# Two transformer blocks on one core: first loads reordered, maxima paced one bank per slot, other steps of the plan moved

## The edit

The constants of the plan move into a table `AT`. The clears of weight buffers get an order of their own, and the thin ones cover only the partitions past row 96. The remaining weights are loaded in two parts; context, k2, Wk, Wq_ca, Wk_ca and Wv_ca are loaded ahead of the plan, and their laying out becomes steps of ScalarE's list. The first two batches' self rows and projections, and the first batch's context and cross rows, get positions of their own. Maxima are placed backwards from the end of each chunk at one bank per slot (0.8 where the next chunk begins early). `settled` reorders ScalarE's and VectorE's lists: a step that empties a misc bank comes ahead of steps whose TensorE work comes behind the bank's next use. The diff, cut; most single positions of `AT` are left out, and the parts of SyncE, TensorE and ScalarE follow the plan.

```diff
+CLOSE = 0.8
+AT = {
...
+    "rows_self": 37,
+    "rows_self_by": 1.2,
+    "self": 54.8,
...
+    "kctx": 12.5,
+    "kctx_by": 2.8,
...
+    "rows_cross": 56,
+    "rows_cross0": 39,
+    "rows_cross_by": 2,
+    "vctx": 12,
+    "vctx_by": 3.8,
...
+    "ffa": 24.9,
+    "ffa_by": -0.99,
...
-            self.before_self(b, 20 * b - 48.8)
-            self.context(b, 20 * b + 10)
+            self.before_self(b, 20 * b - AT["self"] if b > 1 else (-40, -30.2)[b])
+            self.context(b, 20 * b - AT["context"] if b else -33)
...
+        self.act.append((-34, ("lay", "ctx")))
+        self.act.append((-22, ("lay", "late")))
...
-        self.sp.append((-33, ("weights",)))
+        self.sp.append((-39, ("weights", 0)))
+        self.sp.append((-12, ("weights", 1)))
...
+        for engine, empties in ((self.act, "A"), (self.dve, "D")):
+            engine[:] = self.settled(engine, empties)
...
+    def settled(self, engine, empties):
+        at = {step: i for i, step in enumerate(self.pe)}
+        banked = [s for s in self.pe if s[0] in EMPTIED_BY and not (s[0] == "ff2" and s[2] == 0)]
+        again = {s: at[banked[m + MISC_BANKS]] if m + MISC_BANKS < len(banked) else len(at) for m, s in enumerate(banked)}
+        due = [s for s in engine if s[0] in ("hi", "rest") or s in again]
+        due.sort(key=lambda s: again[self.made_by(s)])
+        done, order = set(), []
+        for step in engine:
+            seen = at.get(self.made_by(step), -1)
+            while due and again[self.made_by(due[0])] <= seen:
+                first = due.pop(0)
+                if first not in done:
+                    done.add(first)
+                    order.append(first)
+            if step not in done:
+                done.add(step)
+                order.append(step)
+        return order
...
-        until = None
+        ends, steps, latest = {}, {}, None
+        for c in reversed(range(len(self.chunks))):
+            f, b, groups = self.chunks[c]
+            end = self.first_slot[f.name, b] + GH * f.pairs * groups[0] - LEAD
+            ends[c] = end if latest is None else min(end, latest)
+            steps[c] = 1 if ends[c] == end else CLOSE
+            latest = ends[c] - steps[c] * f.fills * len(groups)
         for c, (f, b, groups) in enumerate(self.chunks):
-            begin = self.first_slot[f.name, b] + GH * f.pairs * groups[0]
-            parts = [key for key in self.fills if key[0] == c]
-            end = begin - LEAD
-            since = end - len(parts) if until is None else until
+            end, parts = ends[c], [key for key in self.fills if key[0] == c]
+            since = end - steps[c] * len(parts)
             for j, key in enumerate(parts):
-                at = since + (j - j % f.tiles + 0.5) * (end - since) / len(parts)
+                at = since + steps[c] * (j - j % f.tiles) + AT["mx"]
                 self.pe.append((at, ("MX", *key)))
...
-        self.pool.append((at + 10.5, ("bias", k, b)))
+        self.pool.append((max(at + AT["bias"], b + 2), ("bias", k, b)))
...
-        self.rows(SELF, b, 20 * b - 32, 0.6 if b == 0 else 1.5)
+        self.rows(SELF, b, 20 * b - AT["rows_self"] if b > 1 else (-28.4, -18.5)[b], AT["rows_self_by"] if b > 1 else 0.3)
...
-        self.rows(CROSS, b, begin - 48, 2)
+        self.rows(CROSS, b, begin - (AT["rows_cross"] if b else AT["rows_cross0"]), AT["rows_cross_by"] if b else 1)
...
-                    sp.wait_ge(cleared, len(CLEARED))
...
+                    if args[0] == 0:
+                        sp.wait_ge(cleared, CLEARED_NO["Wout"])
...
+                    else:
+                        sp.wait_ge(cleared, CLEARED_NO["ff1"])
+                        sp.dma_start(w_ff1[0:HALF, :, :], w["ff_w1"].rearrange("(c p) n -> p c n", c=2)).then_inc(w_rest, 16)
```

More of the change, by code:

```diff
@@ L102 @@
 REST_RING = 2
-CLEARED = ("hT0", "qk", "v1", "hT1", "q2", "Wq", "kctx", "hT2", "ctxT", "cakv", "v2", "Wv", "oT0", "oT1", "o1", "o2", "Wout", "ff1")
-CLEARED_AT = {"hT0": -60, "qk": -60, "v1": -60, "hT1": -46, "q2": -45, "Wq": -44.8, "kctx": -44.6}
+CLOSE = 0.8
+AT = {
+    "pv": 5.7,
+    "evt": 2.4,
+    "evc": 0.3,
+    "mx": 0.5,
+    "mx_read": 1,
+    "NM_dve": 1.6,
+    "MT_pe": 2.5,
+    "MT_act": 3.5,
+    "MD_sp": 3.5,
+    "ln": 5,
+    "rstd": 4,
+    "norm": 3,
+    "bias": 10.5,
+    "lnT": 1,
+    "hi": 1.5,
+    "rest": 2.3,
+    "low": 3,
+    "store": 6,
+    "plain": 1.3,
+    "qk0": 3.2,
+    "qk1": 5.4,
+    "v": 8.3,
+    "rows_self": 37,
+    "rows_self_by": 1.2,
+    "self": 54.8,
+    "context": 10,
+    "kctx": 12.5,
+    "kctx_by": 2.8,
+    "camq": 2.3,
+    "cakv": 5.5,
+    "rows_cross": 56,
[3 more added lines that the diff above has]
+    "vctx_by": 3.8,
+    "outT": 6.5,
+    "out": 8.7,
+    "lnT1": 15.5,
+    "q": 19.6,
+    "outTc": 6.5,
+    "outc": 8.7,
+    "lnT2": 15.5,
+    "ffg": 17.5,
+    "ffg_by": 2.4,
+    "ffa": 24.9,
+    "ffa_by": -0.99,
+    "gelu": 24.3,
+    "gate": 31,
+    "ff2": 34.5,
+    "ff2_by": 1,
+    "xT": 40,
+    "qt": 42.5,
+    "rows_cam": 36,
+    "rows_text0": 28.5,
+    "rows_text1": 20.8,
+    "rows_text2": 20.9,
+    "loadkv": 3.5,
+    "cv": 13.5,
+    "vtext": 3,
+    "vtext_by": 2,
+    "cam2T": 14.6,
+    "cam2q": 16,
+    "cam2_0": 19,
+    "cam2_1": 20.7,
+    "cam2_2": 22.2,
+    "cam2_3": 22.7,
+    "cam2_4": 23.7,
+    "cam2_5": 25.3,
+    "hsumT": 8.3,
+    "fin": 13.7,
+}
+CLEARED = ("hT0", "qk", "v1", "kctx", "cakv", "ctxT0", "hT1", "q2", "Wq", "o1", "o2", "Wout", "ff1", "ctxT1", "v2", "Wv", "hT2", "ctxT2", "oT0", "oT1")
+CLEARED_AT = dict(zip(CLEARED, (-60, -60, -60, -44, -43.9, -43.8, -43.7, -43.6, -43.5, -43.4, -43.3, -43.2, -34.9, -31, -30.9, -30.8, -30.7, -30.6, -25, -24.9)))
 CLEARED_NO = {name: i + 1 for i, name in enumerate(CLEARED)}
@@ L148, in __init__, with made_by @@
             engine[:] = [step for _, step in engine]
+        for engine, empties in ((self.act, "A"), (self.dve, "D")):
+            engine[:] = self.settled(engine, empties)
+    def made_by(self, step):
+        kind, args = step[0], step[1:]
+        if kind in ("hi", "rest"):
+            return args
+        if kind == "exp":
+            u, k = args
+            return "ST", u, k - k % self.units[u][0].tiles
+        if kind == "EVC":
+            f, b, _ = self.runs[args[0]]
+            return "PV", self.last_unit[f.name, b]
+        if kind == "gelu":
+            return "ffg", args[0], 2
+        if kind == "cam2":
+            return "cam2q", args[0]
+        return step
+    def settled(self, engine, empties):
[16 more added lines that the diff above has]
+        return order
     def attention(self):
@@ new lines, in attention @@
+            self.act.append((at + AT["evc"], ("EVC", w)))
+            self.pe.append((at + AT["evt"], ("EVT", w)))
+            self.dve.append((at + AT["evt"] + 1, ("EVT", w)))
+        ends, steps, latest = {}, {}, None
[5 more added lines that the diff above has]
+            latest = ends[c] - steps[c] * f.fills * len(groups)
@@ L170, in attention @@
                 self.pe.append((at, ("MX", *key)))
[L171 to L176, removed]
+                self.dve.append((at + AT["mx_read"] + 0.3 * (j % f.tiles), ("MX", *key)))
+            self.dve.append((end + AT["NM_dve"], ("NM", c)))
@@ L178, in norm @@
+            self.pe.append((end + AT["MT_pe"], ("MT", c)))
+            self.act.append((end + AT["MT_act"], ("MT", c)))
+            self.sp.append((end + AT["MD_sp"], ("MD", c)))
     def norm(self, k, b, at):
-        self.dve.append((at - 5, ("ln", k, b)))
-        self.pool.append((at - 4, ("rstd", k, b)))
-        self.pool.append((at - 3, ("norm", k, b)))
-        self.pool.append((at + 10.5, ("bias", k, b)))
+        self.dve.append((at - AT["ln"], ("ln", k, b)))
+        self.pool.append((at - AT["rstd"], ("rstd", k, b)))
@@ L183, in norm @@
+        self.pool.append((at - AT["norm"], ("norm", k, b)))
+        self.pool.append((max(at + AT["bias"], b + 2), ("bias", k, b)))
         self.pe.append((at, ("lnT", k, b)))
-        self.act.append((at + 1, ("lnT", k, b)))
+        self.act.append((at + AT["lnT"], ("lnT", k, b)))
     def split(self, at, *key):
         self.pe.append((at, key))
-        self.act.append((at + 1.5, ("hi", *key)))
-        self.dve.append((at + 2.3, ("rest", *key)))
-        self.pool.append((at + 3, ("low", *key)))
@@ L191, in split @@
-        self.sp.append((at + 6, ("store", *key)))
+        self.act.append((at + AT["hi"], ("hi", *key)))
+        self.dve.append((at + AT["rest"], ("rest", *key)))
+        self.pool.append((at + AT["low"], ("low", *key)))
+        self.sp.append((at + AT["store"], ("store", *key)))
     def plain(self, at, *key):
         self.pe.append((at, key))
-        (self.act if EMPTIED_BY[key[0]] == "A" else self.dve).append((at + 1.3, key))
+        (self.act if EMPTIED_BY[key[0]] == "A" else self.dve).append((at + AT["plain"], key))
@@ L204, in before_self @@
         self.norm(0, b, at)
```

(118 more changed lines are left out.)

95 lines of the change are left out of this document (39 added, 56 removed).

## The computation

```python
x = attn(ln(x), ln(x), q1, k1, v1, o1, heads=20) + x          # "self"
x = attn(ln(x), context, q2, k2, v2, o2, heads=20) + x        # "cross"
a, g = split(ln(x) @ ff_w1 + ff_b1)
x = (a * gelu(g)) @ ff_w2 + ff_b2 + x
hs   = mha(x @ Wq, enc @ Wk, enc @ Wv, heads=8)               # "text"; enc: first 508 context rows
ca_q = (ca^T @ Wq_ca)[picked rows]                            # ca: last 4 context rows
c1   = mha(ca_q, x, x, heads=8)                               # "cam"
c2   = mha(c1 @ Wq, ca @ Wk_ca, ca @ Wv_ca, heads=8)          # "cam2"
out  = (hs + c2) @ Wout + b_out + x
```

## The kernel as it stood

| | |
|---|---|
| median of 3 runs | 978.66 us (974.56 to 981.21) |
| profiled execution, own time | 981.94 us |
| its span in the profile | 980.1 us, mean granted TensorE clock 0.923 |
| busy: PE (matmul) | 787.8 us (80%) |
| busy: DVE (VectorE) | 585.1 us (60%) |
| busy: ACT (ScalarE) | 527.7 us (54%) |
| busy: POOL (GpSimd) | 261.9 us (27%) |
| chain that ended last | PE 62%, DVE 16%, "issue" 9%, ACT 5%, DMA 4% |

### Profiler output for the unedited kernel

The page is one execution under the profiler, slowest core; times in us unless marked ns, Lnnn a source line. Parts: engine busy times, 40 slices in busy tenths (PEclk is TensorE's granted clock), DMA queues, the critical chain, the costliest instruction groups (busy, mean ns, idle before and its releaser), DMA issues.

```text
span 980.1 us, 17755 instructions
## 1 busy us (share of the span) xinstructions
PE 787.8 (80%) x6664; PEld 439.5 (45%) x6664; DVE 585.1 (60%) x1223; ACT 527.7 (54%) x1068; POOL 261.9 (27%) x292
## 2 busy tenths in 40 slices
PE   3068888888758888988888888888888998888896
PEld 2034444444323332454544454545455665555464
DVE  5245665666537776557574747474726657666772
ACT  2015555655435565556666575757575655444554
POOL 4033445554313330112121211212222331111111
PEclk9556999999879997879999999999999999898999
DMA  2523323332241312111020202120142323333400
GB/s 69 117 79 84 99 70 108 113 100 72 69 115 38 101 52 72 31 31 52 12 68 6 53 29 52 31 52 1 50 119 72 109 68 99 103 105 113 116 29 15
DMA packets 65741, 67.97 MB, mean 69 GB/s; under 512 B 16084, under 2 KB 59736, under 8 KB 63928
## 3 DMA queue, kind: packets, MB, share of 16 engines
q1 hardware_dynamic: 65128, 66.53, 24.7%
q10 hardware_dynamic: 528, 0.31, 0.1%
HBM read 46.61 MB, written 19.78 MB: 68 GB/s over the span
## 4 chain that ended last, share of the span: by engine, by line
PE 62%; DVE 16%; issue 9%; ACT 5%; DMA 4%; POOL 2%; SPq 1%; POOLq 0%; DVEq 0%; ACTq 0%
PE o_bank L871 14%; PE mx_bank L817 10%; DVE neg_max L1110 10%; PE st_bank L846 8%; PE misc L757 8%; PE misc L654 4%; ACT probs L1034 3%; PE misc L661 3%; PE misc L680 3%; PE misc L765 3%; PE misc L712 3%; DVE rest L1086 3%; DMA qc_rows<-mT 2%; PE misc L734 2%; PE misc L647 2%
## 5 line engine op out<-in xcount | busy, mean ns | idle before, releaser
L1110 DVE TENSOR_REDUCE neg_max<-mx_bank 128x1 f32<-128x512 f32 (+3 forms) x640 | 411.4, 682 | 295.4 <-PE mx_bank L817 293.9
L1034 ACT ACTIVATE probs<-st_bank 128x512 f32<-128x512 f32 (+1 forms) x672 | 360.7, 573 | 259.8 <-PE st_bank L846 259.0
L817 PE MATMUL mx_bank<-k_rows,q_rows 48*128 48x256 bf16 (+2 forms) x768 | 183.4, 360 | 65.2 <-DVE neg_max L1110 51.7
L871 PE MATMUL o_bank<-probs,v_rows 128*32 128x256 f32 (+2 forms) x2688 | 186.6, 394 | 3.0 <-ACT probs L1034 2.1
L846 PE MATMUL st_bank<-q_rows,k_rows 50*128 50x256 bf16 (+1 forms) x1216 | 150.6, 282 | 17.2 <-ACT probs L1034 15.2
L817 PEld LDWEIGHTS mx_bank<-k_rows,q_rows 48*128 48x128 bf16 (+1 forms) x768 | 49.7, 98 | 156.0 <-DVE neg_max L1110 99.6
L871 PEld LDWEIGHTS o_bank<-probs,v_rows 128*32 128x32 f32 (+1 forms) x2688 | 78.0, 113 | 66.4 <-issue 33.5
L846 PEld LDWEIGHTS st_bank<-q_rows,k_rows 50*128 50x128 bf16 (+1 forms) x1216 | 60.2, 98 | 105.6 <-issue 54.5
L757 PE MATMUL misc<-hT,w_ff 128*128 128x256 f32 x320 | 77.1, 388 | 4.9 <-ACT hT L927 4.2
L757 PEld LDWEIGHTS misc<-hT,w_ff 128*128 128x128 f32 x320 | 58.3, 190 | 18.2 <-ACT hT L927 6.0
L1247 POOL CAST qk_parts<-rest 128x512 bf16<-128x512 f32 (+2 forms) x24 | 12.9, 536 | 179.0 <-DVE rest L1086 179.0
(11 more groups left out here) (129 smaller groups left out, 964.2 us busy)
## 6 DMA issues: line engine op xcount, KB each, us to landing
ctx_scr<-ff_buf SPq DMA_DIRECT2D x16, 384.0 KB, 2.6
k_rows<-ctx_scr SPq DMA_DIRECT2D x16, 240.0 KB
k_rows<-ctx_scr SPq DMA_DIRECT2D x24, 160.0 KB
kc_rows<-xT_scr SPq DMA_DIRECT2D x48, 80.0 KB
k_rows<-ctx_scr SPq DMA_DIRECT2D x8, 480.0 KB
qk_parts<-cakv_scr SPq DMA_DIRECT2D x8, 480.0 KB, 4.0
qk_scr<-qk_parts SPq DMA_DIRECT2D x16, 192.0 KB, 2.2
k_rows<-ctx_scr SPq DMA_DIRECT2D x8, 320.0 KB
```

Of the source, the lines that this page charges most:

```text
L817: last = nc.tensor.matmul(mx_bank[no % MX_BANKS][0:n_q, r * f.nk:(r + 1) * f.nk], q_of(f, b)[row:row + f.rows, slot, q0:q0 + n_q], k_of(f, ...
L871: last = nc.tensor.matmul(o_bank[HW * k:HW * (k + 1), half_of * f.nq:(half_of + 1) * f.nq], v_tile(f, b, kt, ks, GH * g + k), probs[0:ks, ...
L1034: nc.scalar.activation(probs[:, u % P_RING, k, 0:2 * f.nq], bank[:, 0:2 * f.nq], ACT.Exp, scale=f.scale).then_inc(exp_done, 1)
L1110: nc.vector.tensor_reduce(neg_max[c % 2][0:f.n_q, col:col + f.per_bank], mx_bank[no % MX_BANKS][0:f.n_q, 0:f.per_bank * f.nk].rearrange("p ...
```

## Expected

Bounds: the standstill at the start, then TensorE's small waits in its fixed order. Terms 22 + 20 + 8 = 50 us, from 978.66 to about 929 us; predicted 930 us, range 902 to 955.

## Timing with the edit

The edit saved 10.2% of the run time.

The kernel after takes 879.43 us (median; 877.78 to 879.91), against 978.95 us before (974.56 to 981.21). The ratio is 0.8985, with a 95% interval of 0.8952 to 0.9019: 99.5 us less. The spans of the profiled executions are 876.0 and 980.1 us, 104.1 us apart.

A forecast was written before the change was run, and what follows sets the result against it.

The forecast's parts named there:

- The start, 22 us: Kernel start: late weights out of the first rows' way, bias add moved back; first maxima some 22 us earlier.
- The maxima, 20 us: TensorE's 51.7 us of waits on VectorE's maxima: pairs every two slots save a third to a half, about 20.
- The rest, "8 us together": Earlier self rows and emptying banks in reuse order: most of 11.9 us, part of 16.0; 8 together, allowing for new waits.
- The 11.9 us for self rows: TensorE's one wait for rows; earlier rows for the self batches should remove most of it.
- The way to the other side: TensorE stands at steps with late data in all eight batches, losing 22 us and 10 more: about 990; slower 0.03.

## Looking back

### Why the prediction was right about the direction and saw half of the gain

The forecast was 930 us, 50 us less than before, from three terms: 22 for the start, 20 for the maxima, 8 for the rest. The kernel took 879.4 us, 99.5 less. The main cause of the outcome is what the third term held: the moved steps of the running batches gave about 42 us in the cross, cam and text stages. With the old pacing these stages took 635.6 us with the old positions and 594.0 with the new ones; with the new pacing they took 625.5 and 582.0. The start gave some 26 us, the self stage about 20 and the pacing some 11. In all of it TensorE, which holds most of the chain that ended last, stood still less: 192.3 us before and 98.7 after. Its matmuls also took 10.5 us less at a higher granted clock.

- **The start, 22 us: right.** The chain as read (weight loads that wait for the last memset, the first rows behind them, GpSimd's bias add waiting for a weight) was the hole. Moving only the weight loads and the bias adds in the old kernel gave 25.9 us (954.2 us; 17 to 33 by the interval), with the first maxima at 36.74 us instead of 61.75. That work put into the hole is work taken out of a later stage was said, but not counted.
- **The maxima, 20 us: right in the waits by luck, too large in time.** TensorE's waits on VectorE's maxima fell from 51.7 to 29.3 us, as forecast, but only half of that is the pacing. With the new pacing and the old positions they took 40.4 us, with the new positions and the old pacing 41.1. In time, the pacing gave 10 us from the cross stage on with the old positions, and 12 us with the new ones. With the old pacing put back alone into the new kernel it took 926.3 us, 46.9 more, which is not what the pacing gained: with the old positions of the self stage put back as well it took 898.5 us, only 19.1 more. The new self positions are no good with the old pacing. There VectorE's subtractions that empty the projection banks came behind maxima and statistics, TensorE stood up to 2.0 us, and four times it ran some 11 us at a mean granted clock of 0.53 to 0.55.
- **The rest, "8 us together": the step that failed.** It held the earlier rows and the emptying of banks, discounted for new waits to come. With the positions of the running batches put back the kernel took 931.3 us, 51.9 more than after. The term was priced from two waits of the stretch from 85 to 400 us. Nothing of the last 240 us was in it, though the table of waits had 15.9 us there, on the DMA that brings the cam attention's maxima. That DMA stood behind text rows in the sync engine's queue; putting back those row loads alone cost 13.3 us. Nor was it asked what room between maxima is worth where long projections stand in a bunch: putting back the cross values and the feed-forward alone cost 13.5 us, mostly in the cross stage.
- **The 11.9 us for self rows, in the same term,** came from another place than was read. A row load of the first cross batch held the queue for 16.0 us, with the self rows behind it. Putting that load back alone cost 7.5 us in the new kernel, where the self rows leave earlier and only stores come late. In the old order it was dearer. With the start alone changed the self stage took 253 us, with 11.6 us of this wait in it. With the old pacing and the old self positions, but these rows in their new place, it took 236 us, without the wait. That the rows account for all of the 17 us is not shown, since other steps of the first two batches were moved as well.
- **Whether the terms add up depends on the stage.** From the cross stage on they do: 10 us for the pacing alone and 42 for the positions alone, 54 for both. In the self stage they do not. It took 236 us with both old (and the first cross rows new), 243 with the new pacing alone, 271 with the new positions alone, and 233 with both, read to about 2 us. So the two together gained some 3 us there, and either of them without the other lost 7 or 35.
- **The way to the other side** (TensorE at steps whose data come late, 990 us) did not come about: its waits on VectorE's rest of the context split fell from 16.0 to 2.2 us. With the new pacing and the old positions they were 3.7, so the pacing did most of that. The function that reorders VectorE's and ScalarE's lists moves seven of VectorE's subtractions ahead in the new plan and nothing with the old positions; it was not tried apart, and no share is claimed for it. Nor was it tried which positions make up the rest of the 26 us in the last stage.
- **The clock was left out of the sum.** A wait on TensorE cost more than its length. Between the old pacing alone and the old pacing with the old self positions, the self stage differed by 35 us; 13 were idle time, and 22 the same number of matmuls, within four, at a granted clock of 0.87 instead of 0.96. Of the Trainium skill, the page "TensorE: Matmul & The Clock Gate", in its section "A second HAM failure mode: psum-queue depth-cycling", tells of another kernel in which frequent short idle times between groups of matmuls made the clock swing between its two levels, so that throughput suffered. The traces here agree: with the old pacing it came once per batch (1.00, 0.55, 1.00, 0.55 in successive stretches of 26.5 and 11.5 us), while the kernel after ran at 1.00 from 78 to 228 us, most of the same stage (0.95 over all of it). What in the pattern of work sets off the fall is not settled here: with the start alone changed, TensorE stood still for as large a share of the self stage (48 of 253 us, against 50 of 271) at a clock of 0.94.

### What to carry to other kernels

When a plan moves steps all over a kernel, price it stage by stage from the wait that holds the limiting engine in each, and read the table of waits for the whole span, not only for the stretch that the change names. Look for DMAs that stand in an in-order queue behind one that waits for a free buffer: the wait appears on another transfer than the one that causes it. What it costs to undo one part of a change is not what that part gained: the old pacing cost 46.9 us in the new plan, of which 27.8 were a clash with the new self positions. So undo parts together as well, and compare by stage. And give a wait of TensorE its price in clock, too.

### What the runs showed of the hardware that was not expected

In this kernel a stall of TensorE of 2.00 us went along with a fall to the lower of its two clock levels, 1.2 instead of 2.4 GHz: the same 16 matmuls took 1.90 us instead of 1.07, and the stretch of 11.5 us behind the stall has a mean granted clock of 0.55. With the old pacing such a fall came in every self batch; with the new one the clock stayed at 1.00 for 150 us of that stage. A 2.93 us stall, where the first cross rows held the queue, lies in 30 us at 0.77 and 0.66.
